# One padded array as the source of every big load, in place of four dense ones

### What does this kernel compute?

```python
# x: (2, 128, 128, 128); C = 128, NH = 8 heads, WS = 8, hh = ww = 16
pf = conv(x, Wp, stride=(8, 8)) + bp
pf = gelu((pf - mean) * gamma * rsqrt(var + EPS) + beta)
q = conv1x1(x, Wq, bq)              # per patch: 64 queries
k, v = split(conv1x1(pf, Wkv, bkv)) # per patch: one key, one value
ku, vu = unfold3(k), unfold3(v)     # the 3x3 cells around each patch
attn = softmax(einsum('bpqd,bpdk->bpqk', q, ku) * scale)
out = conv1x1(einsum('bpqk,bpdk->bpqd', attn, vu), Wo, bo)
```

### What does the change do?

One array, data_in, holds 17 blocks ("rows"): eight of weights, seven of x, one for the head and one for mats. In a block, each partition has a slot of 2051 elements (8204 bytes), and its run starts 1026 elements (4104 bytes) into the slot. Blocks start 128 * 6152 / 3 elements apart (about 1.05 MB), rounded down. The host fills this array; before, it filled x_in, head_in, wp_in and mats_in, each with its runs back to back (for weights, the 128 runs of one piece back to back). Destinations, sizes, order and issuing engines of the loads are as before, and two pieces of one row of weights are now neighbours in one slot.

```diff
--- before.py
+++ after.py
@@ -54,6 +54,14 @@
 ROW = WS * CELLS
 
 HEAD = ROW + N_VECS + 2 * NH + C
+
+
+
+PITCH = 2051
+SPACING = 6152
+RUN_AT = 1026
+W_ROW, X_ROW, HEAD_ROW, MATS_ROW = 0, WS, 2 * WS - 1, 2 * WS
+SLOT_ROWS = 2 * WS + 1
 W_PARTS = [[(0, 4), (4, 8)] if kh < WS - 1 else [(0, 4), (4, 6), (6, 8)] for kh in range(WS)]
 
 
@@ -61,7 +69,11 @@
 BIASES_AT = 2
 
 
-def build(nc, x, head, wp, mats, rows, out):
+def row_start(row):
+    return row * C * SPACING // 3
+
+
+def build(nc, data, rows, out):
     from contextlib import ExitStack
 
     F32 = mybir.dt.float32
@@ -174,28 +186,28 @@
                     exps[:, s, e * n * WIN:(e + 1) * n * WIN].rearrange("p (n w c) -> p w n c", n=n, w=3),
                     recips[:, s, e * n:(e + 1) * n].unsqueeze(1).unsqueeze(3).broadcast_to([C, 3, n, 3]))
 
+        def runs(row, a, b):
+            start = row_start(row)
+            return data[start:start + C * PITCH].rearrange("(c n) -> c n", c=C)[:, RUN_AT + a:RUN_AT + b]
+
         block = ctx.enter_context(nc.Block())
 
         @block.sync
         def _(sp):
-            x_at, w_at = 0, 0
-            sp.dma_start(head_sb[:, :], head).then_inc(x_landed[0], 16)
+            sp.dma_start(head_sb[:, :], runs(HEAD_ROW, 0, HEAD)).then_inc(x_landed[0], 16)
 
             for what in LOADS:
                 if what == "mats":
-                    sp.dma_start(mats_sb[:, :, :], mats).then_inc(mats_landed, 16)
+                    sp.dma_start(mats_sb[:, :, :].rearrange("p m o -> p (m o)"), runs(MATS_ROW, 0, 3 * C))\
+                        .then_inc(mats_landed, 16)
                 elif what[0] == "x":
                     kh = int(what[1])
-                    n = C * ROW
-                    piece = x[(kh - 1) * n:kh * n].rearrange("(c n) -> c n", c=C)
-                    sp.dma_start(x_sb[:, kh - 1, :, :].rearrange("p w n -> p (w n)"), piece)\
+                    sp.dma_start(x_sb[:, kh - 1, :, :].rearrange("p w n -> p (w n)"), runs(X_ROW + kh - 1, 0, ROW))\
                         .then_inc(x_landed[kh], 16)
                 else:
                     kh = int(what[1])
                     for n, (a, b) in enumerate(W_PARTS[kh]):
-                        at = (kh * WS + a) * C * C
-                        piece = wp[at:at + (b - a) * C * C].rearrange("(c n) -> c n", c=C)
-                        sp.dma_start(wp_sb[:, kh, a:b, :].rearrange("p w o -> p (w o)"), piece)\
+                        sp.dma_start(wp_sb[:, kh, a:b, :].rearrange("p w o -> p (w o)"), runs(W_ROW + kh, a * C, b * C))\
                             .then_inc(w_landed[kh][n], 16)
 
             for s in range(0, PAIRED, 2):
@@ -350,8 +362,7 @@
         @block.scalar
         def _(act):
             for n, (a, b) in enumerate(W_PARTS[0]):
-                piece = wp[a * C * C:b * C * C].rearrange("(c n) -> c n", c=C)
-                act.dma_start(wp_sb[:, 0, a:b, :].rearrange("p w o -> p (w o)"), piece)\
+                act.dma_start(wp_sb[:, 0, a:b, :].rearrange("p w o -> p (w o)"), runs(W_ROW, a * C, b * C))\
                     .then_inc(w_landed[0][n], 16)
             act.dma_start(rows_sb[:, :, :], rows).then_inc(rows_landed, 16)
             act.wait_ge(var_eps_ready, 1)
@@ -591,11 +602,8 @@
                             np.where(one_head, np.float32(SCALE), np.float32(0)),
                             np.where(one_head, np.float32(1), np.float32(0)), wq.T], axis=1)
     taps = wp.transpose(1, 2, 3, 0)
-    shared = {
-        "wp_in": np.concatenate([taps[:, kh, a:b].reshape(-1) for kh in range(WS) for a, b in W_PARTS[kh]]),
-        "mats_in": np.stack([kv[:, 0].reshape(C, C).T, kv[:, 1].reshape(C, C).T, wo.T], axis=1),
-        "rows_in": np.stack([bk, bv])[None],
-    }
+    mats = np.stack([kv[:, 0].reshape(C, C).T, kv[:, 1].reshape(C, C).T, wo.T], axis=1).reshape(C, 3 * C)
+    shared = {"rows_in": np.stack([bk, bv])[None]}
 
     sides = [slice(0, CONV), slice(HH - 1, HH - 1 - CONV, -1)]
     patches = x.reshape(B, C, HH, WS, WW, WS)
@@ -603,12 +611,17 @@
     in_maps = []
     for b, i, j in quadrants:
         mine = patches[b][:, sides[i]][:, :, :, sides[j]].transpose(2, 0, 4, 1, 3).reshape(WS, C, ROW)
-        arrays = {"x_in": mine[1:].reshape(-1), "head_in": np.concatenate([mine[0], small], axis=1), **shared}
+        data = np.zeros(row_start(SLOT_ROWS - 1) + C * PITCH, np.float32)
+        for row, runs in enumerate([taps[:, kh].reshape(C, WS * C) for kh in range(WS)] + list(mine[1:]) +
+                                   [np.concatenate([mine[0], small], axis=1), mats]):
+            start = row_start(row)
+            data[start:start + C * PITCH].reshape(C, PITCH)[:, RUN_AT:RUN_AT + runs.shape[1]] = runs
+        arrays = {"data_in": data, **shared}
         in_maps.append({name: np.ascontiguousarray(a, dtype=np.float32) for name, a in arrays.items()})
 
     nc = bacc.Bacc("TRN2", target_bir_lowering=False, num_devices=CORES)
     args = [nc.dram_tensor(name, in_maps[0][name].shape, mybir.dt.float32, kind="ExternalInput").ap()
-            for name in ("x_in", "head_in", "wp_in", "mats_in", "rows_in")]
+            for name in ("data_in", "rows_in")]
     args.append(nc.dram_tensor("out", (C, STEPS, STEP_PIX), mybir.dt.float32,
                                kind="ExternalOutput").ap())
     build(nc, *args)
```

### Where does the old version spend its time?

One profiled execution on the slowest core, in us unless ns is written; L12 is line 12 of the kernel. 1 busy time (PEld: TensorE's weight loads), 2 busy tenths in 40 slices (PEclk: granted clock), 3 DMA queues, 4 the chain that ended last, 5 costly groups with the idle time before them and its releaser, 6 DMA issues.

```text
span 51.3 us, 1826 instructions; the slowest of 8 cores (49.2 to 51.3 us)
## 1 busy us (share of the span) xinstructions
PE 39.3 (77%) x809; PEld 30.7 (60%) x809; DVE 17.1 (33%) x52; ACT 22.6 (44%) x43; POOL 12.4 (24%) x27
## 2 busy tenths in 40 slices
PE   3990009999999999999999948939979992789100
PEld 4980004595571967539499838929959991779000
DVE  0000006500000000000000017988999999993300
ACT  0270007720325505055040099995973938596400
POOL 5993000000000000000000000074976766550000
PEclk9999975555599988888888889999999999999999
DMA  0298989899999999999851000000000046187780
GB/s 0 50 235 178 239 251 348 283 286 330 280 336 275 314 369 325 342 338 253 328 187 42 0 0 13 0 0 13 0 0 13 0 176 233 67 339 262 254 310 8
DMA packets 4760, 9.32 MB, mean 182 GB/s; under 512 B 529, under 2 KB 1170, under 8 KB 4754
## 3 DMA queue, kind: packets, MB, share of 16 engines
q1 hardware_dynamic: 4320, 8.57, 51.7%
q10 hardware_dynamic: 434, 0.66, 5.4%
HBM read 7.12 MB, written 2.10 MB: 180 GB/s over the span
## 4 chain that ended last, share of the span: by engine, by line
PE 49%; ACT 14%; DMA 14%; DVE 12%; POOL 3%; issue 1%
PE ps_b L234 22%; PE ps_a L225 19%; DMA head_sb<-head_in 14%; ACT v_heads L383 4%; DVE sums L503 3%; ACT exps L392 3%; PE ps_a L316 3%; DVE attn_t L513 3%; ACT L373 3%; ACT out_sb L408 2%; DVE shifted L498 2%; DVE recips L508 2%; PE ps_a L333 2%; PE ps_b L333 2%; POOL attn L573 1%
## 5 line engine op out<-in xcount | busy, mean ns | idle before, releaser
L234 PEld LDWEIGHTS ps_b<-x_sb,wp_sb 128*64 128x64 f32 x224 | 10.0, 155 | 3.5 <-issue 3.4
L364 ACT ACTIVATE q_sb<-ps_a,head_sb 128x512 f32<-128x512 f32 x8 | 5.5, 685 | 10.8 <-PE ps_a L225 10.8
L234 PE MATMUL ps_b<-x_sb,wp_sb 128*64 128x81 f32 x224 | 10.1, 255 | 0.0
L561 POOL TENSOR_TENSOR shifted<-copied,maxes 128x288 f32<-128x288 f32 x3 | 2.1, 687 | 29.2 <-DVE maxes L493 29.2
L225 PE MATMUL ps_a<-x_sb,head_sb 128*64 128x512 f32 x28 | 8.6, 721 | 0.0
L473 DVE TENSOR_TENSOR k_heads<-ps_a,head_sb 128x144 f32<-128x144 f32 (+2 forms) x3 | 1.0, 376 | 20.8 <-PE ps_a L260 20.8
L573 POOL TENSOR_TENSOR attn<-exps,recips 128x144 f32<-128x144 f32 x15 | 6.7, 467 | 3.6 <-DVE recips L508 3.5
L276 PE MATMUL ps_b<-k_heads,q_sb 128*32 128x72 f32 x256 | 5.5, 242 | 0.3 <-DVE k_heads L473 0.3
L276 PEld LDWEIGHTS ps_b<-k_heads,q_sb 128*32 128x32 f32 x256 | 5.1, 112 | 0.6 <-DVE k_heads L473 0.5
L225 PE MATMUL ps_a<-head_sb 128*64 128x512 f32 x4 | 2.0, 1088 | 3.9 <-DMA head_sb<-head_in 3.9
L392 ACT ACTIVATE exps<-shifted 128x288 f32<-128x288 f32 x8 | 3.6, 444 | 2.4 <-DVE shifted L498 1.9
(11 more groups left out here) (47 smaller groups left out, 42.6 us busy)
## 6 DMA issues: line engine op xcount, KB each, us to landing
wp_sb<-wp_in SPq DMA_DIRECT2D x13, 256.0 KB, 11.4
x_sb<-x_in SPq DMA_DIRECT2D x7, 324.0 KB, 11.0
out<-out_sb SPq DMA_DIRECT2D x2, 512.0 KB, 3.4
out<-out_sb SPq DMA_DIRECT2D x3, 256.0 KB, 2.6
wp_sb<-wp_in ACTq DMA_DIRECT2D x2, 256.0 KB, 7.8
head_sb<-head_in SPq DMA_DIRECT2D x1, 399.5 KB, 7.0
wp_sb<-wp_in SPq DMA_DIRECT2D x2, 128.0 KB, 11.1
mats_sb<-mats_in SPq DMA_DIRECT2D x1, 192.0 KB, 10.5
```

The costliest lines, as they stand in the source:

```text
L234: mm = nc.tensor.matmul(ps_b[half:half + COLS, CONV_BANK, 0:CELLS], wp_sb[:, kh, kw, half:half + COLS], pixels(kh)[:, kw, :], start=(kh + ...
L364: nc.scalar.activation(q_sb[:, :, :, kh * WS:(kh + 1) * WS].rearrange("p i j w -> p (i j) w"), ps_a[:, kh % Q_BANKS, :].rearrange("p (w n) ...
```

### How long did it take before?

| | us |
|---|---|
| time before, median of 3 runs | 53.49 (53.41 to 53.88) |
| the profiled execution's own time | 53.26 |
| its span, slowest core (6) | 51.3 |
| spans of all cores | 49.2 to 51.3 |
| PE busy | 39.3 (77% of the span) |
| ACT busy | 22.6 (44%) |
| DVE busy | 17.1 (33%) |
| POOL busy | 12.4 (24%) |

### What happened to the run time?

The kernel now needs 12.4% more time.

The changed kernel takes 60.09 us (median of 4 runs, 59.88 to 60.73) against 53.66 us for the kernel before in the same comparison: a ratio of 1.124, with a 95% interval of 1.108 to 1.139. The profiled execution took 59.88 us.

A forecast was written before the change was run, and what follows sets the result against it. The prediction took the slowest core's first stage as bound by the head load's landing, then TensorE. The head landing 0.9 us sooner gave 53.49 - 0.9 = 52.6 us, range 51.4 to 54.3 us.

The forecast's parts named there:

- Where the change acts: All loads: no instruction and no byte is removed, sources move to runs 8204 bytes apart, so only transfer rates can move.
- the wide, odd spacing would spread the reads: Early loads on core 6: rate rises from 187 to 253 GB/s to about 280, so the head lands 0.9 us sooner.
- The path: Slowest core's first stage: bound by the head's landing (7.00 us in flight), then TensorE unbroken from 7.78 to 29.49 us.
- the head's gain: First load on the slowest core: lands 0.9 us sooner, TensorE idles 0.9 us less, and the total falls by 0.9 us.
- The reason given for the low early rate: Core 6, 2.6 to 7.8 us: busy engines wait in reads because packed runs keep sixteen engines in one small memory piece.
- The other side: Weights' odd, far-apart starts make reads 8% slower; core 6's head and later weights cost 0.5 us each: 54.5 us; chance 0.26.
- the clock only for a gain: TensorE's clock, granted at 0.50 from 8 us, may come back a little sooner; nothing was added for this.

### Why was the prediction wrong?

The main cause of the measured outcome, 60.09 us for 53.66, is the pitch (the distance between the starts) of 8204 bytes between the 128 runs of each load, read by eight cores at once. With the pitch changed to 6156 bytes and the slots' lead-in shortened to fit, every block start as it was, the kernel took 54.95 us. With blocks 1.31 MB apart in place of 1.05, 8204 bytes took 58.12 us and 10252 bytes 54.39 us.

- **Where the change acts: right.** The prediction said that no instruction and no byte changes and that only the rate of the transfers can move. The packet count (4760) and the bytes (9.32 MB) stayed, and 6.0 of the 6.6 us of added span lie before the end of the convolution, which came at 35.49 us in place of 29.52.
- **The step that failed: that the wide, odd spacing would spread the reads.** It was to lift the slowest core's rate of 187 to 253 GB/s between 2.6 and 7.8 us to about 280, so that the first load, the head, would land 0.9 us sooner and the whole kernel end 0.9 us sooner (1.18 MB in 4.2 us in place of 5.2 is 1.0 us, a small slip). The spacing is odd by 12 bytes only. Over 128 runs the starts move by only 127 x 12 = 1524 bytes modulo 8192 (counted as the remainder on division by 8192), so all 128 runs of a load start within 1.5 KB of one place in every 8192 bytes. The slowest core's rate fell to 168 and 133 GB/s from 2.6 to 5.2 us and to 150 to 158 from 16 to 28 us. Packed runs, in which the prediction saw the crowding, are the ones that cover all places. The spacing should have been reduced modulo 8192 before the word "spread" was used.
- **The path was wrong with it.** The prediction kept TensorE, fed by loads that arrive ahead of it, as the limit behind the head, and took the head's gain over to the total. On core 6, the slowest before, the head did land sooner, 5.9 us after its issue in place of 7.0, but its convolution ended at 34.95 us in place of 29.52; on the seven other cores the head landed later. In the changed kernel the slowest core waits for a load of x that is in flight for 19.22 us.
- **The reason given for the low early rate was not one.** The engines were 81 to 109% busy at 187 to 253 GB/s, and the prediction put it down to the dense addresses. The kernel before on one core, with the same layout, read at 391 GB/s from 4 to 8 us, while its eight cores together had 215 to 256 each. Most of the low rate came from cores reading together. In each of the pairs 0/1, 2/3, 4/5 and 6/7 of the kernel before, one core had its head after 4.0 to 4.4 us and the other after 5.8 to 7.0; one core alone had it after 3.7. None of the seven other layouts run on eight cores was clearly faster than the kernel before; the closest, one array without any gaps, took 53.31 us and was 0.8% over by its ratio.
- **The other side was named, with a wrong mechanism and too small.** It had odd starts and runs far apart make every read 8% slower, for 54.5 us. Runs with a pitch of 10252 bytes start just as oddly and lie farther apart, and took 54.39 us, 1.4% over the kernel before (0.5 to 2.4%). So odd starts and gaps, with blocks 1.31 MB apart, together cost about that much. Even the 54.5 us stood outside the stated range of 51.4 to 54.3. The loss by the pitch came in stretches of less than half the rate, not as some per cent on each read.
- **A second part was not thought of.** Blocks stand 1,049,940 or 1,049,944 bytes apart, close to 2^20 (1,048,576). With every load gapless again but the blocks at these distances, the kernel took 56.37 us (4.9% over the kernel before, 3.7 to 6.1%); with the blocks 1.31 MB apart 54.12 us (1.2% over, but anywhere from 2.0% under to 4.3% over), and with them back to back in one array 53.31 us (0.8% over, 0.0 to 1.6%). That the distance costs is shown by the first and the last of these, and by the pitch of 8204 bytes (12.4% over with blocks 1.05 MB apart, 7.5% with 1.31); that 1.31 MB is free of it rests on the medians. The two parts do not add up: the distance costs 2.0 us at the pitch of 8204 bytes (60.09 against 58.12) and 2.25 us in gapless loads (56.37 against 54.12), while at a pitch of 6156 bytes and 1.05 MB the kernel is only 2.8% over.
- **Cores were treated as independent, and they are not.** On one core the two layouts take 48.83 and 46.12 us (one run each), a difference of 2.7 us; on eight it is 6.4 us. In the changed kernel, core 1 had 362 GB/s while core 0 had 188 (8 to 12 us), later 161 while core 0 had 389 (24 to 28 us), and in between (16 to 20 us) both together had 283. The other three pairs took such turns too: from 24 to 28 us four cores, one of each pair, had 378 to 402 GB/s and their partners 150 to 161. Before the change, core 0 read at 293 to 356 GB/s in every stretch from 8 to 24 us, and from 16 to 20 us the two had 304 + 308 = 612. The Trainium skill, HBM Reference, Specifications (TRN2), says that the two cores of a domain share its bandwidth, about 716 GB/s. The 612 GB/s lie under that figure and agree with it. The 283 GB/s of the changed kernel are less than half of what the same two cores had before, so plain bandwidth is not what ran out. No run had two cores at work, so it is not shown that the partner in the pair, and not the other six, is what slows a core.
- **The clock fell too, but cost the slowest core nothing.** Once the loads fell behind, TensorE of the slowest core was busy for 1.07 us of 4 and then was granted 0.50, the 1.2 GHz level, from 24 to 28 us. What it did behind the last load it waited for took 4.74 us, against 5.06 us for the same queries and taps on the slowest core before, so on this path the loads alone count. Three of the four cores that caught up first (0, 5 and 6) did pay for it, as from some 23 to 24 us on they were bound by TensorE: core 0's first queries after the wait, from 24.08 us at a granted clock of 0.50, took 1.98 us, and as many of them at a granted clock of 1.00, from 30.57 us, 0.87 us. The prediction had looked at the clock only for a gain.

That reads which share some address bits crowd on one part of the memory is an inference from how the time follows the pitch and the distance; the runs do not show the part, nor all of the bits that choose it. They are not the low bits alone: block distances of 1.05 and 1.31 MB leave the same remainder when divided by 8192 and by 262,144, and yet differ by 2.0 us at the pitch of 8204 bytes. The Trainium skill, DMA: Bandwidth & Descriptors, Latency and other measured facts, reports a loss of this kind for row pitches of 512 KiB to 8 MiB at powers of two, growing with the pitch, says that 4 KiB of padding cured it at 4 MiB and 192 bytes did not, and calls the mechanism an inference too. The runs here agree in kind near 8 KiB, a pitch far below those: 12 bytes over it have the loss (58.12 us), and 2060 bytes over it do not (54.39 us), both with blocks 1.31 MB apart. A pitch of exactly 8192 bytes was not run. Why one core of each pair goes first, and by which bits 1.05 MB hurts, stays open.

### What carries over to other kernels?

A transfer's cost can depend on where its runs start modulo large powers of two, and not only on their length, so reduce every pitch modulo 8 KB and every distance between concurrent transfers modulo 1 MB: "not a power of two" is not enough when it is one plus a few bytes. Back-to-back runs inside a load are not safe by themselves: they lost 4.9% with loads about 1 MiB apart and at most 1.6% with loads right behind one another. Where slots are needed, pitches a quarter of 8 KB away from it (6156, 10252 bytes) came within 3% here. Measure a layout with all cores running, since one core alone showed less than half of the loss.

### What did the runs show that was not expected?

- A pitch change of 2048 bytes, with the same packets and bytes, moved the kernel by 5.1 us (60.09 against 54.95).
- Fully packed 256 KB and 324 KB loads lose 3 us when their blocks start 1.05 MB apart and not right behind one another (56.37 against 53.31 us). With the weights' 2048-byte runs 4096 bytes apart it is nearly the same (56.77 us).
- Under the bad pitch, bandwidth is shared unevenly in time: one core of each pair runs at 378 to 402 GB/s while the other has 150 to 161, and earlier it was the other way round.
- With the layout of before, one core alone reads the kernel's data at 381 to 399 GB/s from 4 to 20 us, and eight at once at 291 to 356 each from 8 to 24 us.
